# Regrouped first loads and an earlier second embedding in a transformer block with routed experts

**Trace summary.** One profiled execution on the slowest core, in us unless ns is written; L12 is line 12 of the kernel. 1 busy time (PEld: TensorE's weight loads), 2 busy tenths in 40 slices (PEclk: granted clock), 3 DMA queues, 4 the chain that ended last, 5 costly groups with the idle time before them and its releaser, 6 DMA issues.

```text
span 353.0 us, 9030 instructions
## 1 busy us (share of the span) xinstructions
PE 280.4 (79%) x3260; PEld 226.8 (64%) x3261; DVE 201.7 (57%) x444; ACT 143.1 (41%) x250; POOL 158.0 (45%) x182
## 2 busy tenths in 40 slices
PE   2207877998899969995883679979999999999930
PEld 1104645695578746773662569878998989898920
DVE  5174877478767895688333447174846556483300
ACT  1011634473367327741730317073545446372200
POOL 6025540171335553425234235554564656474352
PEclk9755998999899989996888559999999999999985
DMA  6757110101010000100176701188879777741110
GB/s 179 246 166 253 55 42 2 37 4 35 7 36 8 17 23 18 26 17 24 32 247 180 262 13 16 48 251 256 278 223 293 200 248 238 226 143 47 42 45 23
DMA packets 30606, 39.78 MB, mean 113 GB/s; under 512 B 6687, under 2 KB 19781, under 8 KB 30570
## 3 DMA queue, kind: packets, MB, share of 16 engines
q10 hardware_dynamic: 13598, 18.36, 17.2%
q1 hardware_dynamic: 13708, 15.55, 14.3%
q0 software_dynamic: 3264, 5.39, 5.3%
HBM read 35.24 MB, written 4.46 MB: 112 GB/s over the span
## 4 chain that ended last, share of the span: by engine, by line
PE 59%; DVE 12%; DMA 11%; issue 7%; POOL 4%; ACT 2%; ACTq 1%; POOLq 1%; DVEq 0%; SPq 0%
PE SC L1301 16%; PE PV L1724 6%; PE X L1724 6%; DVE smax L1029 6%; DMA pos_sb<-in_pos 4%; DMA id_list<-ids,place 3%; PE SC L1381 3%; PE PV L1301 2%; PE SC L1536 2%; DMA xn<-rows_h,idx_h 2%; PE PV L1316 2%; PE X L1301 2%; PE X L1321 2%; PE X L1631 2%; PE SC L1548 2%
## 5 line engine op out<-in xcount | busy, mean ns | idle before, releaser
L1301 PE MATMUL SC<-w_emb_hl,w_hi 128*128 128x208 f16 x512 | 71.4, 257 | 4.0 <-issue 2.2
L1301 PE MATMUL SC<-w_emb_hl,w_lo 128*128 128x208 f16 x256 | 65.7, 257 | 0.0
L1301 PEld LDWEIGHTS SC<-w_emb_hl,w_hi 128*128 128x128 f16 x512 | 48.7, 100 | 6.3 <-issue 2.6
L866 ACT ACTIVATE w_emb_hl<-SC,b_gate 128x208 f32<-128x208 f32 x64 | 27.6, 432 | 55.2 <-PE SC L1301 53.4
L596 POOL TENSOR_TENSOR pack<-qk,pack 128x256 f16<-128x256 f32 x24 | 15.6, 672 | 56.2 <-ACT pack L742 56.2
L1266 DVE SCALAR_TENSOR_TENSOR w_lo<-w_raw,w_hi 128x1024 f16<-128x1024 f32 x28 | 34.4, 1227 | 9.4 <-ACT w_hi L887 9.4
L1724 PE MATMUL PV<-w_raw,u 128*104 128x256 f32 x128 | 38.5, 382 | 0.0
L1239 DVE SCALAR_TENSOR_TENSOR u<-SC,b_lin,w_emb_hl 128x208 f32<-128x208 f32 x64 | 25.8, 429 | 21.7 <-ACT w_emb_hl L866 21.4
L1724 PE MATMUL X<-w_raw,u 128*104 128x256 f32 x128 | 38.1, 379 | 0.0
L1029 DVE TENSOR_REDUCE smax<-SC 128x8 f32<-128x1024 f32 (+2 forms) x28 | 31.6, 1155 | 4.0 <-PE SC L1416 4.0
L697 POOL DMA_INDIRECT out<-O,idx_out x16 | 25.9, 1616 | 11.6 <-issue 11.3
(11 more groups left out here) (213 smaller groups left out, 581.7 us busy)
## 6 DMA issues: line engine op xcount, KB each, us to landing
w_raw<-in_w ACTq DMA_DIRECT2D x64, 256.0 KB, 5.1
w_raw<-in_w SPq DMA_DIRECT2D x32, 256.0 KB, 6.1
patch_sb<-in_patches SPq DMA_DIRECT2D x4, 303.0 KB, 4.0
rows_h<-h SPq DMA_DIRECT2D x8, 128.0 KB
rows_x<-x_hl SPq DMA_DIRECT2D x8, 128.0 KB
w_emb_hl<-in_w_emb ACTq DMA_DIRECT2D x3, 256.0 KB, 5.1
w_raw<-in_w_qkv SPq DMA_DIRECT2D x1, 768.0 KB, 13.2
h<-in_txt SPq DMA_DIRECT2D x8, 91.0 KB
```

The costliest lines, as they stand in the source:

```text
L866: act.activation(sigm[:, k % 2, :], up_banks[k % 4][:, TT:2 * TT], ACT.Sigmoid, scale=1 / WS, bias=b1_gate[u][:, k:k + 1]).then_inc(sig_do ...
L1301: ins = pe.matmul(dst, a, b, start=(n == 0), stop=(n == len(terms) - 1))
```

**Timings so far.**

| what | value |
|---|---|
| time, median of 3 (lowest to highest) | 354.27 us (352.07 to 354.94) |
| the profiled execution's own time | 355.26 us |
| its span in the profile | 353.0 us |
| TensorE matmul busy | 280.4 us (79%) |
| VectorE / ScalarE / GpSimd busy | 201.7 / 143.1 / 158.0 us |
| 0 to 20.6 us: TensorE / VectorE busy, transfer engines' share | 4.82 / 7.38 us, 0.62 |
| 20.6 to 30.1 us: TensorE / VectorE busy, transfer engines' share | 1.51 / 6.77 us, 0.83 |
| 30.1 to 41.0 us: TensorE / VectorE busy, transfer engines' share | 10.90 / 6.63 us, 0.30 |

**Reference program.**

```python
patches = x.reshape(B, C, Hp, p, Wp, p).transpose(0, 2, 4, 1, 3, 5).reshape(B, Hp * Wp, C * p * p)
tokens = jnp.einsum('bnf,df->bnd', patches, w) + b
emb = jnp.concatenate([cls, tokens], axis=1) + pos          # 8 x 37 x 256
h = jnp.concatenate([emb, txt], axis=1)                     # 8 x 165 x 256
h = h + attention(layernorm(h), W_qkv, W_o)                 # rotary on Q and K, causal softmax
h = h + experts(layernorm(h), router_w, router_b, w1, b1, w2, b2)   # expert of the largest logit
```

**Modification.** Positions, class row and bias are laid out on the host as one array of 101 rows with two vectors each, and come in one load on SyncE's queue, second behind the first patches. The constants come in two loads: identity and rotary tables first, the rest later. The QKV, router, output and bias loads move from SyncE's queue to ScalarE's. Patches get two buffers, the second in the spare part of an expert weight buffer, so pair 1's patches are loaded at once. TensorE embeds pair 1 directly behind pair 0, into another bank, ahead of the first transposes. The split of the QKV weights is cut into two halves on ScalarE and VectorE, the constant casts are dealt out around pair 0's rotary work, and the head selector is written by ScalarE. Scores of item 0 of pair 0 go ahead of the third pack transposes. The diff, with renamed signals and declarations left out:

```diff
+NFIRST = COLS["sin"][1]          # columns reordered: ident, cos, sin, then the rest
...
+        pos_parts = sb("pos_parts", [128, 2, D])
+        pos_sb = pos_parts[:, 0, :]
...
+        patch_of = [patch_sb[:, :, :], spare[:, 2 * H * S:2 * H * S + KP * PR].rearrange("p (k n) -> p k n", k=KP)]
...
         def emb_bank(p):
-            return (PV if p else X)[0:PR, 0, 0:D]
+            return (X, SC[1], PV, PV)[p][0:PR, 0, 0:D]
...
             def load_patches(i):
-                sp.wait_ge(emb_ready.sem, emb_ready.before(i))
-                sp.dma_start(patch_sb[:, :, :], patches[bass.ds(i, 1)].rearrange("a p k n -> p (a k) n")
-                             ).then_inc(patches_in.sem, 16)
+                if i > 1:
+                    sp.wait_ge(emb_ready.sem, emb_ready.at(i - 2, 1))
+                sp.dma_start(patch_of[i % 2], patches[bass.ds(i, 1)].rearrange("a p k n -> p (a k) n")
+                             ).then_inc(patches_in[i % 2].sem, 16)
...
             load_patches(0)
+            sp.dma_start(pos_parts[0:PR, :, :], pos).then_inc(pos_in.sem, 16)
+            sp.dma_start(C[:, 0:NFIRST], consts[:, 0:NFIRST]).then_inc(first_consts_in.sem, 16)
+            load_patches(1)
             load_text(0)
-            for dst, src, done in ((C[:, :], consts, const_in), (wq_raw[:, :, :], w_qkv, wq_in), (rw_sb[:, :, :], router_w, rw_in),
-                                   (rb_sb[:, :], router_b.broadcast_to((128, E)), rb_in), (wo_sb[:, :, :], w_o, wo_in),
-                                   (b1_all[:, :, :], b1, b1_in)):
-                sp.dma_start(dst, src).then_inc(done.sem, 16)
-            load_patches(1)
+            sp.dma_start(C[:, NFIRST:], consts[:, NFIRST:]).then_inc(const_in.sem, 16)
             load_text(1)
...
-            for u in range(2):
-                act.dma_start(cls_b_sb[TAILS * u:TAILS * u + 1, :], cls_b[0:1, :]).then_inc(cls_in.sem, 16)
-                act.dma_start(cls_b_sb[TAILS * u + 1:TAILS * u + EMB, :], cls_b[1:2, :].broadcast_to((EMB - 1, D))
-                              ).then_inc(cls_in.sem, 16)
-            for u in range(2):
-                act.dma_start(pos_sb[TAILS * u:TAILS * u + EMB, :], pos).then_inc(pos_in.sem, 16)
+            for dst, src, done in ((wq_raw[:, :, :], w_qkv, wq_in), (rw_sb[:, :, :], router_w, rw_in),
+                                   (rb_sb[:, :], router_b.broadcast_to((128, E)), rb_in), (wo_sb[:, :, :], w_o, wo_in),
+                                   (b1_all[:, :, :], b1, b1_in)):
+                act.dma_start(dst, src).then_inc(done.sem, 16)
             act.wait_ge(wq_in.sem, wq_in.at(0, 1))
-            act.activation(wq_h[:, :, :], wq_raw[:, :, :], ACT.Copy, scale=WS).then_inc(split_h.sem, 1)
-            act.wait_ge(const_ready.sem, const_ready.at(0, 14))
+            for c in range(2):
+                act.activation(wq_h[:, c, :], wq_raw[:, c, :], ACT.Copy, scale=WS).then_inc(split_h.sem, 1)
+            act.wait_ge(const_in.sem, const_in.at(0, 1))
+            act.activation(head_sel[:, :, :], const("head_rows").rearrange("p (h a) -> p h a", a=1
+                                                                           ).broadcast_to((128, H, 128)), ACT.Copy
+                           ).then_inc(heads_ready.sem, 1)
+            act.wait_ge(filled.sem, filled.at(0, 9))
...
+            dve.wait_ge(pos_in.sem, pos_in.at(0, 1))
+            dve.tensor_tensor(pos_sb[0:PR, :], pos_parts[0:PR, 0, :], pos_parts[0:PR, 1, :], ALU.add).then_inc(pos_ready.sem, 1)
...
             embedding(0)
             first_moments(0)
-            dve.wait_ge(split_h.sem, split_h.at(0, 1))
-            dve.scalar_tensor_tensor(out=wq_l[:, :, :], in0=wq_raw[:, :, :], scalar=WS, in1=wq_h[:, :, :],
-                                     op0=ALU.mult, op1=ALU.subtract).then_inc(w_ready.sem, 1)
+            def low_weights(c):
+                dve.wait_ge(split_h.sem, split_h.at(0, c + 1))
+                dve.scalar_tensor_tensor(out=wq_l[:, c, :], in0=wq_raw[:, c, :], scalar=WS, in1=wq_h[:, c, :],
+                                         op0=ALU.mult, op1=ALU.subtract).then_inc(w_ready.sem, 1)
+
+            low_weights(0)
             normed(0, h[0], xn, mv, rstd, xn_done, rsqrt1)
+            low_weights(1)
             low_xT(0)
+            embedding(1)
+            first_moments(1)
+            cast_constants(((ident, "ident"), (identb, "ident"), (ident_x, "ident_x"), (mask_main, "mask_main"),
+                            (mask_main_x, "mask_main_x"), (mask_tail, "mask_tail")))
+            for t in range(3):
+                rotary(0, t)
+            cast_constants(((mask_t_main_x, "mask_t_main_x"), (mask_t_main, "mask_t_main"), (mask_t_tail, "mask_t_tail"),
+                            (before, "before"), (base, "list_base"), (ids_f, "id0")))
             dve.wait_ge(rb_in.sem, rb_in.at(0, 1))
             dve.wait_ge(b1_in.sem, b1_in.at(0, 1))
-            for t in range(3):
-                rotary(0, t)
-            embedding(1)
-            first_moments(1)
             project_out(-1)
...
             embed(0, True)
-            pe.wait_ge(const_ready.sem, const_ready.at(0, 14))
+            embed(1)
+            pe.wait_ge(first_consts_in.sem, first_consts_in.at(0, 1))
+            turn_xn(0)
+            pe.wait_ge(w_ready.sem, w_ready.at(0, 2))
+            for t in range(3):
+                project(0, t)
             pe.wait_ge(filled.sem, filled.at(0, 9))
             pe.wait_ge(filled_too.sem, filled_too.at(0, 6))
-            turn_xn(0)
-            pe.wait_ge(w_ready.sem, w_ready.at(0, 1))
-            for t in range(3):
-                project(0, t)
-            embed(1)
+            pe.wait_ge(const_ready.sem, const_ready.at(0, 13))
+            pe.wait_ge(heads_ready.sem, heads_ready.at(0, 1))
             pe.wait_ge(wo_in.sem, wo_in.at(0, 1))
             pe.wait_ge(rw_in.sem, rw_in.at(0, 1))
             project_out(-1)
```

More of the change, by code:

```diff
@@ L59 @@
 _at = 0
-for _name, _n in (("ident", 128), ("ident_x", 128), ("mask_main", MAIN), ("mask_main_x", MAIN), ("mask_t_main_x", MAIN), ("mask_tail", S), ("mask_t_main", S), ("mask_t_tail", TAIL), ("cos", 4 * 8), ("sin", 4 * 8),
+for _name, _n in (("ident", 128), ("cos", 4 * 8), ("sin", 4 * 8), ("ident_x", 128), ("mask_main", MAIN), ("mask_main_x", MAIN),
+                  ("mask_t_main_x", MAIN), ("mask_tail", S), ("mask_t_main", S), ("mask_t_tail", TAIL),
                   ("before", 128), ("head_rows", H), ("expert_m8", E), ("valid", 3), ("pad_place", 3),
@@ L122, in before, with build @@
         return self.at(rnd, 0)
-def build(nc, patches, txt, w_emb, cls_b, pos, w_qkv, w_o, router_w, router_b, w1, b1, w2, b2, consts, slots, out):
+def build(nc, patches, txt, w_emb, pos, w_qkv, w_o, router_w, router_b, w1, b1, w2, b2, consts, slots, out):
     rows_x = nc.dram_tensor("rows_x", (NTOK + 1, 2 * D), F16).ap()
@@ L173, in build @@
         head_sel = sb("head_sel", [128, H, 128], F16)
-        cls_b_sb = sb("cls_b_sb", [128, D])
-        pos_sb = sb("pos_sb", [128, D])
+        pos_parts = sb("pos_parts", [128, 2, D])
+        pos_sb = pos_parts[:, 0, :]
         wq_h = sb("wq_h", [128, 2, 3 * D], F16)
@@ L286, in build @@
         passed = sig("passed", 1)
+        first_consts_in = sig("first_consts_in", 1, 16)
         const_in = sig("const_in", 1, 16)
         emb_w_in = [sig(f"emb_w_in{n}", 1, 16) for n in range(3)]
-        cls_in = sig("cls_in", 4, 16)
-        pos_in = sig("pos_in", 2, 16)
+        pos_in = sig("pos_in", 1, 16)
         wq_in = sig("wq_in", 1, 16)
@@ L295, in build @@
         b1_in = sig("b1_in", 1, 16)
[L296 to L299, removed]
+        const_ready = sig("const_ready", 13)
+        heads_ready = sig("heads_ready", 1)
+        split_h = sig("split_h", 2)
+        w_ready = sig("w_ready", 2)
+        pos_ready = sig("pos_ready", 1)
         filled = sig("filled", 9)
         filled_too = sig("filled_too", 6)
-        patches_in = sig("patches_in", 1, 16)
+        patches_in = [sig(f"patches_in{n}", 1, 16) for n in range(2)]
         txt_in = [sig(f"txt_in{p}", 4, 16) for p in range(PAIRS)]
@@ L387, in build @@
         every = {
-            "sync": [passed, const_in, wq_in, wo_in, rw_in, rb_in, b1_in, patches_in, *txt_in, h_out, rows_out, *w1_in, *w2_in, *b2_in, first_in, second_in, idx_in, slots_in, early_in],
+            "sync": [passed, first_consts_in, const_in, pos_in, *patches_in, *txt_in, h_out, rows_out, *w1_in, *w2_in, *b2_in, first_in, second_in, idx_in, slots_in, early_in],
             "gpsimd": [cleared, idx_x_ready, idx_h_ready, idx_out_ready, filled_too, rsqrt1, rsqrt2, pack_lo, xn_done, xn2_done, x2_lo],
-            "scalar": [*emb_w_in, cls_in, pos_in, xT_hi, kT_tail, v_ready, pack_hi, qT_ready, mT_ready, exp_done, ot_odd, oT_ready, x2_hi,
-                       x2T_ready, ew_hi, gT_ready, sig_done, split_h],
```

(47 more changed lines are left out.)

**Effect.** New time over old: 1.0159, so slower.

The changed kernel takes 359.57 us (median of 4 runs, 359.25 to 360.69) against 354.61 us before. The ratio is 1.0159, with a 95% interval of 1.0104 to 1.0214: slower by about 5 us, where 346.8 us was forecast. The profiled execution has a span of 357.2 us, 4.2 us longer than before.

The account below looks back on a forecast made before the run. QKV weights landing at 17 us were to set the first projection's start, 22.4 us against 30.10: 7.7 us less, minus 0.5 for the head selector, plus 0.3 behind the projection, gain 7.5. Forecast 346.8 us, range 343.5 to 350.3.

Parts of the forecast that it names:

- The step that failed first: Before the first projection: one positions load and a shorter list finish the first embedding and moments before the QKV weights are split.
- 17 us estimated for the landing: Before the first projection: QKV weights, behind the embedding weights alone on the other queue, land at 17 us, against near 18.9.
- the 22.4 of the forecast sum: First projection's start: 17 + 0.74 + 0.87 + 1.06 + 2.35 + 0.4 us, against 30.10, so 7.7 us less.
- the forecast's own way to no gain: Regrouped loads crowd the transfer engines, QKV weights or second constants land near 24 us, added waits: 354 us; within 1% 0.10.
- later stages keep their lengths: Behind the projection: stage lengths stay unchanged, so the gain of 7.5 us should reach the end.
- the reordering behind the projection wins 0.3 us: Behind the projection: the second embedding leaves the path, but little more is won: 0.3 us.
- The wait of the first of them for the last constant casts: TensorE's first pack transposes, at 40.67 us before, now wait for constant casts behind all rotary work, limiting the gain to 0.3 us.
- the half microsecond taken off for it: Head selector on ScalarE: about 2 us, just fits before the turned rows unless second constants are late; 0.5 us taken off.

**Why the prediction was wrong.**

**The main cause.** The change gathers positions, class row and bias into one load of 101 rows of 2 KB (202 KB), and that load is carried by a single one of the 16 transfer engines. Its 101 packets of 2 KB run one after another, from 4.57 to 18.84 us; padded to 128 rows, the same load runs up to 19 packets at a time and ends at 6.15 us. From 12.8 to 18.0 us the engines' share is 0.07, about 1/16, at 27 GB/s. At that rate 202 KB are, by estimate, 7.5 us of one engine; the packets took 14.3 us, as rows of other loads ran between them, and those loads were late as well: the positions were used at 19.62 us, the first texts at 24.58 us, and the first projection started at 32.41 us instead of 30.10. Padding the same array to 128 rows, with nothing else altered, brings the projection to 24.61 us and the time from 359.57 to 352.45 us, from 1.6% slower than before the change to 0.5% faster. Merging the six small loads into the one of 101 rows in the old kernel, and nothing else, makes that kernel slower by 2.0% (359.69 us).

The kernel before had the same fault in a smaller size. Its two loads of positions have 37 rows each, a prime number too: their 74 packets of 1 KB run from 10.26 to 19.91 us, never two at once, and from 15.75 to 19.10 us the engines' share is 0.07 there as well, at 24 GB/s. The forecast laid that wait to the number and the order of the loads. No run pads those.

The Trainium skill's page "DMA: Bandwidth & Descriptors", section "Why a DMA increments its semaphore by 16 and not by 1", says that a load issued from SyncE or ScalarE is split over the largest number of engines up to 16 that divides the slowest dimension, leaving out those of size 1, of both its sides, and gives 127 partitions as a case of one engine. By that rule 101 rows, a prime number, go to one engine as well and 128 rows to sixteen. The traces agree: packets one by one and a share of 0.07 with 101 rows, and no wait of VectorE for the positions with 128.

**The step that failed first** was the assumption that with one load of positions and a shorter list ahead, the first embedding and its moments would be done before the QKV weights are split, so that the weights set the start. The number of loads was counted and their bytes, not the engines that each can use. The weights themselves went better than forecast: their split began at 15.48 us, with 17 us estimated for the landing. They simply were not what came last. Even with 128 rows they are not; then the texts land at 16.64 us and the projection starts at 24.61 us, not at the 22.4 of the forecast sum. The forecast had the additions and moments done before the weights were split; in the run they began at 16.77 us, when the texts were there. Of the forecast's own way to no gain, weights or second constants as late as 24 us, one half came: the second constants were late (ScalarE waited for them until 26.26 us), but the chain runs through neither.

**The second step that failed** was that later stages keep their lengths and that the reordering behind the projection wins 0.3 us. From the first projection to the negated row maxima of pair 0's scores the time grew from 25.70 to 28.85 us, a loss of 3.15 us. The pack transposes stand between: TensorE turns the packed queries and keys of the three row tiles, the first 32 transposes for two tiles, the next 16, the third transposes, for the last. The wait of the first of them for the last constant casts was named in the forecast, but only as what keeps the gain small; no loss was put down for it. TensorE sat idle for 3.41 us until those casts were done, and then the 32 transposes ran at a granted clock of 0.59, mostly the lower level (1.2 GHz), in 3.19 us where they had taken 1.95 at the full one. With 128 rows, letting the transposes wait for the first 7 casts only brought the negated maxima 2.50 us nearer to the projection (30.52 to 28.02 us). The other part, putting the first scores (item 0) ahead of the third transposes, was in the diff and got no term in the sum. Those scores wait for the second copy of the turned queries; the transposes behind them need only the first. Putting the old order back, with 128 rows and the later cast wait, took another 3.56 us off that stretch (28.02 to 24.46 us). With 101 rows, moving the cast wait alone left the time at 358.84 us; putting the order back as well brought it to 355.32 us (ratio 1.0033, 0.9997 to 1.0070), with the late start still in it.

How much of the order's part is waiting and how much clock can be read with 128 rows and the later cast wait, counted from each kernel's projection: the third transposes start 14.60 us behind it with the order swapped and 12.73 us with it put back (1.87 us), and take 1.83 us at a granted clock of 0.50 and 1.07 us at 1.00 (0.76 us). Together that is the 2.63 us by which, counted so, the second maxima come earlier. The two hang together, since TensorE is idle for 2.47 us ahead of this work with the order swapped and for 1.75 us with it put back; no run held the clock and changed the order alone, and none put the order back without the later cast wait.

**What held.** The head selector, which the change moves to ScalarE, took 1.91 us (2 were estimated) and ended before the turned rows came, so the half microsecond taken off for it was not lost there. An earlier start does reach the end once both losses are gone: with 128 rows, the later cast wait and the old order the kernel takes 349.01 us. That this lies inside the forecast range of 343.5 to 350.3 us is in part luck. Its projection starts at 24.36 us, 2 us later than the sum of 22.4, still set by the texts and not by the weights; and the stretch from there to the negated maxima is 24.46 us, 1.24 us shorter than before where 0.3 was forecast. The negated maxima come 6.98 us earlier than before the change, and the spans of the two profiled executions differ by 6.5 us (353.0 and 346.5, at granted clocks of 0.892 and 0.911). The medians of the same chip differ by 4.9 us (353.92 to 349.01; by the interval 2.3 to 7.1 us), so whether some of the gain is lost behind these maxima stays open.

In the traces the late start accounts for 2.31 us, where a gain was forecast, and the stretch behind it for 3.15 us; of these 5.46 us the span shows 4.2 and the median 5.0 us. Within their intervals the two repairs add: from 1.0159, padding to 128 rows alone takes 0.0213, and the later cast wait with the old order 0.0126, which by their sum gives 0.982; all of it together measured 0.9867 (0.9798 to 0.9936).

**What to carry to other kernels.**

Before merging small loads, look at the row count of the merged one: 101 rows, a prime number, ended up on one transfer engine, and the mark of it here was a stretch in which the engines' share stood at 0.07, near 1/16, at 24 to 27 GB/s. Padding to 128 rows moved 54 KB more and won 7.1 us. In an order that one engine works through strictly, put first what needs the earliest input: the scores with their later input delayed the transposes behind them by 1.87 us, and these then ran at half the granted clock and took 0.76 us longer.

**What the hardware showed that was not expected.**

- A transfer of 202 KB in 101 rows held up others: 96 KB of constants issued behind it landed after 16.9 us, and after 5.3 us when the positions had 128 rows.

The same transfer issues in the kernel with 128 rows, 0 to 25 us (columns as above):

```profile
pos_parts<-in_pos SPq DMA_DIRECT2D x1, 256.0 KB, 4.0
C<-in_consts SPq DMA_DIRECT2D x1, 96.0 KB, 5.3
```

- It also held up the issuing engine: with 101 rows SyncE needed 6.88 us for the two text issues behind it, with 128 rows 0.96 us. The transfer on one engine thus delayed loads that were not yet issued, the later constants among them (issued at 16.11 us instead of 5.76).
- Loading more bytes was faster: 256 KB landed in 4.0 us, where the last packet of 202 KB ended at 18.84 us, 16 us after its issue at 2.55 us.
